# Degree counts and scatters of a two-layer graph network: duplicates merged per tile, scatters in even and odd sets, setup folded into the first stage

## The edit

Duplicates are merged only inside a tile: one comparison block and one product a tile. Tiles of equal `dst` in neighbouring tiles are kept apart in time: windows of 14 tiles send their even tiles, then their odd ones, each odd tile after its two neighbours have landed, with one semaphore a slot; values computed on the chip serialize a window where a run of equal `dst` would reach further than a neighbour. Groups are of seven tiles (ten of 28 placed in the first stage); a wait for landed scatters now counts windows of 14 instead of groups of 5. The setup program is dissolved into the start of the main one. VectorE makes the step vector of one tile in seven (as ±0.5, with a one-hot of 2). In layer 1 the last landings are watched by TensorE instead of by the queue that loads keys, and `weigh(k)` is issued one round earlier.

The core of the diff:

```diff
-    G1, G2 = 5, 8
-    SPARE_ROWS = 2 * G1
+    G1, G2 = 7, 8
+    WT = 2 * G1
+    SPARE_ROWS = WT
...
-    EARLY, PLACED, FIRST_AT, SPACING = 8, 12, 10, 3
-    CHUNKS = 3
+    EARLY, PLACED, FIRST_AT, SPACING = 3, 10, 10, 3
+    CHUNKS = 2
+    NWIN, HT = LIVE // WT, LIVE // 2
...
-        def scatter(pool, g):
-
-            def add(t):
+        EVENS = [WT - 2] + list(range(0, WT - 2, 2))
+        ODDS = [WT - 1] + list(range(1, WT - 1, 2))
+        def through(w):
+
+            return 16 * (w + 2)
+
+        def scatter(pool, w):
+
+            def add(j):
+                t = w * WT + j
                 pool.indirect_dma_start(
                     out=table[:, :], out_offset=bass.IndirectOffsetOnAxis(ap=dest[:, t:t + 1], axis=0),
-                    in_=flat(msgs)[:, t * D:(t + 1) * D], in_offset=None, compute_op=ALU.add).then_inc(s_sent[g % 2], 16)
-
-            first, others = g * G1, [g * G1 + j for j in members(g)][1:]
-            before, landed = s_sent[(g - 1) % 2], 16 * G1 * ((g - 1) // 2 + 1)
-            pool.wait_ge(s_pay, g + 1)
-            pool.wait_ge(s_dest, g + 1)
-            if others:
-                if g > 2:
-                    pool.wait_ge(before, pool.value_load(hold[0:1, g - 1:g], min_val=16 * G1, max_val=16 * G1 * NS))
-                elif g:
-                    pool.wait_ge(before, landed)
+                    in_=flat(msgs)[:, t * D:(t + 1) * D], in_offset=None, compute_op=ALU.add).then_inc(s_sent[j], 16)
+
+            pool.wait_ge(s_pay, 2 * (w + 1))
+            pool.wait_ge(s_dest, 2 * (w + 1))
+            if w:
+                everything = pool.value_load(hold_all[0:1, w:w + 1], min_val=16, max_val=through(NWIN))
+                for j in ODDS:
+                    pool.wait_ge(s_sent[j], everything)
+                    pool.sem_inc(pool_go, 1)
+            preceding = pool.value_load(hold[0:1, w:w + 1], min_val=16, max_val=through(NWIN))
+            for n, j in enumerate(EVENS):
+                if w:
+                    pool.wait_ge(s_sent[j], through(w - 1))
+                if w and j == 0:
+                    pool.wait_ge(s_sent[WT - 1], through(w - 1))
+                if n:
+                    pool.wait_ge(s_sent[EVENS[n - 1]], preceding)
+                    pool.sem_inc(pool_go, 1)
+                add(j)
+            if w:
+                for j in ODDS:
+                    pool.wait_ge(s_sent[j], through(w - 1))
+                pool.sem_inc(s_landed, 1)
+            for n, j in enumerate(ODDS):
+                pool.wait_ge(s_sent[j - 1], through(w))
+                if j + 1 < WT:
+                    pool.wait_ge(s_sent[j + 1], through(w))
+                pool.wait_ge(s_sent[ODDS[n - 1] if n else EVENS[-1]], preceding)
                 pool.sem_inc(pool_go, 1)
-                for t in others:
-                    add(t)
-            if g:
-                pool.wait_ge(before, landed)
-                pool.sem_inc(s_landed, 1)
-            add(first)
-
-        def pairs(same, j, lo, hi):
-
-            base = j * (j + 1) // 2
-            return same[:, (base + lo) * P:(base + hi) * P]
+                add(j)
+
...
-                dve.scalar_tensor_tensor(out=pairs(same[g % len(same)], j, 0, j + 1), in0=keyT[g % 2][:, 0:(j + 1) * P],
-                                         scalar=flat(dst_k)[:, t:t + 1], in1=upto[:, (ORDER - 2 - j) * P:(ORDER - 1) * P],
+                dve.scalar_tensor_tensor(out=block_of(same[g % len(same)], j), in0=keyT[g % 2][:, j * P:(j + 1) * P],
+                                         scalar=flat(dst_k)[:, t:t + 1], in1=upto,
                                          op0=ALU.is_equal, op1=ALU.mult, accum_out=seen[:, t:t + 1]).then_inc(s_same, 1)
...
-            for o in range(n):
-                for j in range(o, n):
-                    t = g * G1 + j
-                    m = nc.tensor.matmul(tot[:, o * D:(o + 1) * D], pairs(same[g % len(same)], j, o, o + 1),
-                                         flat(msgs)[:, t * D:(t + 1) * D], start=(j == o), stop=(j == n - 1))
+            for j in range(n):
+                t = g * G1 + j
+                m = nc.tensor.matmul(tot[:, j * D:(j + 1) * D], block_of(same[g % len(same)], j),
+                                     flat(msgs)[:, t * D:(t + 1) * D], start=True, stop=True)
             m.then_inc(s_tot, 1)
...
-            EARLY_BIG = 2
+            EARLY_BIG = 3
...
-                with nc.Block() as block:
-                    @block.sync
-                    def _(sp):
-                        sp.dma_start(flat(src_i), src_tiles[:, :]).then_inc(indices, 16)
-                        sp.dma_start(flat(dst_i), dst_tiles[:, :]).then_inc(indices, 16)
-                        sp.wait_ge(cleared, 1)
...
-                        sp.wait_ge(params, 16 * N_PARAMS)
-                        sp.wait_ge(emptied, 16 * (1 + -(-beyond.shape[1] // zeros.shape[1])))
...
+            def sync_setup(sp):
+                sp.dma_start(flat(src_i), src_tiles[:, :]).then_inc(indices, 16)
+                for h in range(2):
+                    load_big(sp, 0, 0, h)
+                sp.dma_start(flat(dst_i), dst_tiles[:, :]).then_inc(dst_indices, 16)
+                sp.wait_ge(cleared, 1)
+                for j in range(J):
+                    sp.dma_start(WeB[DE * j:DE * (j + 1), D * j:D * (j + 1)], We[:, :]).then_inc(params, 16)
+                    sp.dma_start(beB[0:1, D * j:D * (j + 1)], be.rearrange("(a d) -> a d", a=1)).then_inc(params, 16)
...
+            def gpsimd_setup(pool):
+                pool.memset(WeB[:, :], 0.0).then_inc(cleared, 1)
+                pool.memset(lneps[:, :], EPS).then_inc(const, 1)
+                pool.memset(ones[:, :], 1.0).then_inc(const, 1)
+                pool.memset(ident[:, :], 0.0).then_inc(const, 1)
+                pool.wait_ge(const, 3)
+                pool.affine_select(out=ident[:, :], in_=ident[:, :], compare_op=ALU.not_equal, fill=1.0,
+                                   base=0, pattern=[[-1, P]], channel_multiplier=1).then_inc(const, 1)
+                pool.wait_ge(indices, 16)
...
+            def clear_slots(pool):
+
+                for j in range(WT):
+                    pool.dma_start(table[N + j * P:N + (j + 1) * P, :], zeros[:, 0:D]).then_inc(s_sent[j], 16)
...
+                    sync_setup(sp)
+                    load(0)
+                    for h in range(2):
+                        load_big(sp, 0, 1, h)
+                    sync_empty(sp)
+                    sp.wait_ge(g_xs[0], 16 * J)
+                    for h in range(2):
+                        load_big(sp, 0, 2, h)
+                    for k in range(1, NL):
...
+                    gpsimd_setup(pool)
                     for g in range(NL):
+                        if g == 2:
+                            gpsimd_ramps(pool)
+                            clear_slots(pool)
...
+                            near = (ORDER - 1) * P
+                            dve.scalar_tensor_tensor(out=pair_clash[:, 0:HT - 2], in0=psum[3][0:HT, 0:HT - 2], scalar=bottom[:, 0:1], in1=order[0:HT, near + 2:near + HT],
+                                                     op0=ALU.is_ge, op1=ALU.mult, accum_out=clash[:, 0:1]).then_inc(tile_max, 1)
+                            dve.wait_ge(tile_max, 3)
+                            dve.scalar_tensor_tensor(out=pair_clash[:, :], in0=psum[3][0:HT, 0:LIVE], scalar=bottom[:, 1:2], in1=order[0:HT, near + 2 - HT:near + 2 + HT],
+                                                     op0=ALU.is_ge, op1=ALU.mult, accum_out=clash[:, 1:2]).then_inc(tile_max, 1)
...
+                            dve.tensor_scalar(meets_by[:, :], meets[:, :], 0.0, 16.0, ALU.is_gt, ALU.mult).then_inc(tile_row, 1)
+                            dve.wait_ge(tile_row, 6)
+                            dve.tensor_tensor(hold[:, :], meets_by[:, :], held[:, :], ALU.add).then_inc(tile_row, 1)
+                            dve.scalar_tensor_tensor(out=hold_all[:, :], in0=meets_by[:, :], scalar=-16.0, in1=held[:, :],
+                                                     op0=ALU.add, op1=ALU.add).then_inc(tile_row, 1)
...
+            def by_vector(j):
+                return j == G1 // 2
...
-                    sp.wait_ge(s_landed, sp.value_load(need_1[0:1, k:k + 1], min_val=1, max_val=NS))
-                    sp.dma_start(rows[k % B].rearrange("p c d -> p (c d)"), node_rows(table, k)).then_inc(p1_in[k % B], 16)
+                    sp.wait_ge(s_landed, sp.value_load(need_1[0:1, k:k + 1], min_val=1, max_val=NWIN))
+                    sp.dma_start(rows[k % B].rearrange("p c d -> p (c d)"), node_rows(table, k)).then_inc(rows_in[k % B], 16)
...
-                for g in range(EARLY, NS):
-                    scatter(pool, g)
-                pool.wait_ge(s_sent[(NS - 1) % 2], 16 * (G1 * ((NS - 1) // 2) + len(members(NS - 1))))
+                for w in range(EARLY, NWIN):
+                    scatter(pool, w)
+                for j in range(WT):
```

(186 more changed lines are left out.)

241 lines of the change are left out of this document (85 added, 156 removed).

## What the kernel has to compute

```python
h = relu(layernorm(x))
# layer 0 (GIN): messages to dst, then two products, each with a batch norm over all nodes
messages = h[src] + relu(edge_attr @ We + be)
agg = segment_sum(messages, dst, num_segments=100000)
h = (1 + epsilon) * h + agg
h = relu(batchnorm(h @ W1 + b1, g1, beta1))
h = relu(batchnorm(h @ W2 + b2, g2, beta2))
x = x + h
# layer 1 (GCN): degrees counted over src
h = relu(layernorm(x))
deg = segment_sum(ones, src, num_segments=100000)
inv = where(deg > 0, rsqrt(deg), 0)
agg = segment_sum((inv[src] * inv[dst])[:, None] * h[dst], src, num_segments=100000)
x = x + agg @ W.T + b
```

## The kernel as it stood

| | |
|---|---|
| time, median of 3 (lowest to highest) | 1816.06 us (1816.0 to 1817.5) |
| the profiled execution: its own time, and the span of its trace | 1817.33 us, 1815.6 us |
| busy: TensorE, VectorE, ScalarE, GpSimd | 74%, 71%, 64%, 67% |
| DMA, mean over the span | 250 GB/s |
| granted TensorE clock, mean | 0.916 of full speed |

### One profiled run, no edit

How to read it: one execution, slowest core, us unless ns; L and a number is a source line. 1 busy time by engine, 2 the same in 40 slices (tenths; PEclk the granted TensorE clock), 3 DMA queues, 4 the chain that set the end, 5 groups by cost and what they waited for, 6 DMA issues and landing times.

```text
span 1815.6 us, 25715 instructions
## 1 busy us (share of the span) xinstructions
PE 1348.4 (74%) x6474; PEld 845.5 (47%) x6474; DVE 1290.5 (71%) x4725; ACT 1165.4 (64%) x2008; POOL 1213.9 (67%) x1005
## 2 busy tenths in 40 slices
PE   2745565649999999997999988777777676767760
PEld 0123333326678555554444444344334566666660
DVE  5999999977676645454777755454545999999960
ACT  3999999998964767775777666555555344444430
POOL 6666666656888887677675005657673588888887
PEclk9986666659999999999999999999999799999995
DMA  6999999974557999987866499999999466556553
GB/s 217 366 353 344 340 345 338 310 217 72 71 93 190 348 347 350 325 317 284 238 208 202 154 409 403 396 407 404 404 404 383 128 89 93 93 91 94 88 68 33
DMA packets 198072, 454.49 MB, mean 250 GB/s; under 512 B 45040, under 2 KB 96896, under 8 KB 191700
## 3 DMA queue, kind: packets, MB, share of 16 engines
q1 hardware_dynamic: 120670, 399.87, 60.3%
q0 software_dynamic: 75264, 52.35, 19.9%
q10 hardware_dynamic: 2016, 0.92, 0.2%
HBM read 285.58 MB, written 167.44 MB: 250 GB/s over the span
## 4 chain that ended last, share of the span: by engine, by line
DMA 24%; DVE 17%; PE 15%; POOL 9%; issue 6%; ACT 3%; SPq 1%; POOLq 0%; ACTq 0%; DVEq 0%
DMA work<-y_feature_major 10%; PE psum L1138 9%; DMA out_dram<-big 6%; POOL out_dram L206 6%; DMA rows<-out_dram 4%; DMA out_dram<-big,places 3%; PE psum L1028 2%; DVE work L1358 2%; DVE m_st L1311 2%; POOL out_dram L1277 2%; DVE rows L1358 2%; DVE work L1307 2%; DVE work L1345 2%; DVE rows L1345 2%; PE psum L985 2%
## 5 line engine op out<-in xcount | busy, mean ns | idle before, releaser
L206 POOL DMA_INDIRECT out_dram<-big,places x196 | 317.9, 1622 | 111.7 <-issue 81.0
L1265 POOL DMA_INDIRECT big<-out_dram,dst_i x196 | 200.3, 1022 | 240.0 <-issue 210.1
L1277 POOL DMA_INDIRECT out_dram<-big,places x196 | 311.6, 1590 | 72.4 <-issue 51.3
L1454 PE MATMUL psum<-work,w 128*128 128x512 f32 x392 | 200.8, 637 | 90.3 <-ACT work L1398 90.1
L507 POOL DMA_INDIRECT big<-in_x_dram,src_i x196 | 192.4, 982 | 99.2 <-issue 65.0
L732 POOL DMA_INDIRECT norm<-inv_sqrt_degree,src_i x196 | 185.1, 945 | 70.9 <-issue 64.8
L1286 DVE TENSOR_SCALAR work<-work,cols 128x1024 f32<-128x1024 f32 x98 | 74.7, 762 | 183.7 <-ACT work L1406 183.6
L1028 PE MATMUL psum<-work,w 128*128 128x512 f32 x392 | 184.4, 593 | 0.2 <-ACT work L1079 0.2
L1398 ACT ACTIVATE work<-work,bn_t,bn_s 128x1024 f32<-128x1024 f32 x66 | 81.8, 1240 | 152.5 <-DMA work<-y_feature_major 149.4
L1138 PE MATMUL psum<-work,w 128*128 128x512 f32 x392 | 170.7, 598 | 8.2 <-ACT work L1128 8.2
L620 ACT ACTIVATE big<-big,n_nm,n_rs 128x128 f32<-128x128 f32 x400 | 156.3, 484 | 0.0
(11 more groups left out here) (194 smaller groups left out, 3100.7 us busy)
## 6 DMA issues: line engine op xcount, KB each, us to landing
work<-y_feature_major SPq DMA_DIRECT2D x132, 512.0 KB, 6.6
rows<-out_dram SPq DMA_DIRECT2D x98, 512.0 KB, 6.2
rows<-in_x_dram SPq DMA_DIRECT2D x98, 512.0 KB, 12.0
out_dram<-big SPq DMA_DIRECT2D x73, 528.0 KB, 14.1
y_feature_major<-work SPq DMA_DIRECT2D x66, 512.0 KB, 5.2
big<-in_x_dram SPq DMA_DIRECT2D x50, 512.0 KB, 7.6
n_x<-in_x_dram SPq DMA_DIRECT2D x48, 512.0 KB, 7.7
out_dram<-big SPq DMA_DIRECT2D x24, 1024.0 KB, 5.8
```

What stands on the lines that cost most here:

```text
L206: pool.indirect_dma_start(out=table[:, :], out_offset=bass.IndirectOffsetOnAxis(ap=dest[:, t:t + 1], axis=0), in_=flat(msgs)[:, t * D:(t + ...
L1265: pool.indirect_dma_start(out=edge_rows[:, g * J + j, :], out_offset=None, in_=out[:, :], in_offset=bass.IndirectOffsetOnAxis(ap=dst_i[:, ...
L1277: pool.indirect_dma_start(out=out[:, :], out_offset=bass.IndirectOffsetOnAxis(ap=dest[:, n:n + 1], axis=0), in_=edge_rows[:, n, :], in_off ...
L1454: m = nc.tensor.matmul(psum[u % 2][:, h * BANK:(h + 1) * BANK], w2[:, :], feats[u % 2][:, h * BANK:(h + 1) * BANK], start=True, stop=True)
```

## A guess before measuring

VectorE and DMA were taken to bound the first stage, TensorE and then ScalarE the second. Terms 12 + 8 + 30 - 5 + 5 = 50 us less gave 1766 us, range 1732 to 1797.

## Timing with the edit

New time over old: 0.9698, so faster.

The kernel takes 1761.53 us (median of 4, 1758.79 to 1763.48) against 1816.03 us before: a ratio of 0.9698, 95% interval 0.9684 to 0.9712, some 55 us faster. The span of the profiled execution went from 1815.6 to 1761.7 us.

A forecast was written before the change was run, and what follows sets the result against it.

The forecast's parts named there:

- The second stage: Merging and counting stage: merging products fall to a third, about 65 us less, then ScalarE bounds; first pass 30 us earlier.
- The setup program: Start of the kernel: some 17 us of transfers are missing in the first 45 us; loads started at once regain 12 us.
- VectorE's lighter first stage: First stage, 100 to 300 us: narrower comparisons take about 18 us off VectorE; with DMA at 0.97, 8 us counted.
- The scatters: GpSimd's scatters before the first pass: they hardly quicken, and more waits in the program cost about 5 us.
- strongest way to a slower kernel: Scatters slow from 2.0 to 2.6 us, last lands near 830 us, first pass waits: about 1830 us; slower overall given 0.05.
- Layer 1: Layer 1, where scatters need 1.59 us each back to back: they begin one round earlier, 5 us less.

## Afterwards

### Why the prediction was right

It gave 1766 us and the kernel takes 1761.5, by the mechanism that it named for the largest term. That the sum came so near is luck in part: two terms are off by 18 and 14.5 us, in opposite directions.

The main cause: in the second stage, where duplicates are merged and degrees counted, TensorE has a third of the merging products (94.9 us to 32.9), with VectorE and ScalarE lightened beside it, and the first pass over the table starts 47.9 us sooner behind the first stage. With the products issued three times over the changed kernel took 1799.1 us, which gives back 37.6 of the 55 us; with longer comparisons and all step vectors on ScalarE as well it took 1802.0 us and gives back 40. The second stage is then still 7.4 us shorter than before, up to 6.5 of which are products that the tripling leaves out. So the stage's gain is products, with comparisons and step vectors making room for it, and nothing shows for the scatters beyond the few us by which runs differ.

**The second stage, said to give 30 us, gave 48.** This is a mis-sized term. The prediction set ScalarE as the next bound and was right there: with all step vectors on ScalarE again the kernel took 1773.1 us, 11.6 more. But it counted less than half of what TensorE sheds, without working out how short ScalarE would let the stage become: its 88.4 us of step vectors and 18.0 us of copied sums would fit into some 106 us (an estimate), and the stage came down to 119.8. Before, TensorE did 71.5 us of counts and 94.9 us of products, and when the counts were done (at 530 us) it went on with almost nothing but products, 19.9 of 20 us from 540 us on; after, it is 76.7 and 32.9 us, so the sum fell by 57 us, and 48 arrived. These are the counts before, the stretch from 540 us on, and the counts after:

```profile
L977 PE MATMUL psum<-rows 128*128 128x396 f16 x392 | 71.5, 339 | 1.7 <-DVE rows L895 1.7
```

```profile
540.00:560.00 20.00, 19.91 (x179) 19.68 (x178) 18.80 (x73) 5.83 (x8) 17.25 (x10) 1.00 0.66 132
```

```profile
L1071 PE MATMUL psum<-rows 128*128 128x398 f16 x392 | 76.7, 340 | 2.3 <-DVE rows L986 1.7
```

The three savings hold each other up: the kernel before with a third of the products alone took 1805.4 us, only 12 us less, since ScalarE was then full (20.00 of 20 us) and behind it VectorE's wide comparisons; and in the changed kernel 35 us more of comparisons cost 14 us (12.5 at the first load of the first pass). From 433 to 493 us the changed kernel has TensorE busy for 59.5, ScalarE for 60.0 and VectorE for 51.0 of 60 us. The Trainium skill (Perfetto Trace Analysis, "Identifying the Most-Contended Engine") says to work first on the engine of highest occupancy, and to judge how much TensorE has left by its weight loads or its share of the peak rate, not by its matmul time. The traces agree on the second point (with all step vectors on ScalarE the matmuls fill 58.6 of 60 us again, while the weight loads fall from 35.7 to 27.9 us). On the first they leave it open: in the kernel before, from 440 to 520 us, it would by the weight loads name ScalarE (73.5 of 80 us) ahead of TensorE (53.3 of 80 us), and no run relieves ScalarE alone in the kernel before.

**The setup program, said to give 12 us, gave nothing, and VectorE's lighter first stage, said to give 8, gave 9; together 6.7.** The first step held: the first store of the first stage came 13.6 us sooner, and the first 45 us moved 276 GB/s instead of 217, about half of what was missing against the 342 of later. By the second store 7.0 of the 13.6 us were left (40.05 us instead of 47.05). VectorE stood 3.8 us there for gathered rows and ScalarE 6.3 us for VectorE; whether that is the cause was not tested. The rest was lost in something that the prediction passed over: the new ranges of tiles go back and forth between TensorE and VectorE, and TensorE stood 28.2 us at one of their waits with the next edge features behind it in its program (the wait ended at 56.6 us, the features ran at 57.0), so that ScalarE waited 10.2 us for those. At the tenth store the changed kernel was 2.5 us behind. With these steps moved one round later ScalarE's wait was 0.7 us, the tenth store came 6.4 us ahead of before, and the kernel took 1753.0 us. The comparisons all lie behind the tenth store (the first at 111.8 us before, 114.8 after), and from there to the last store the stage took 296.9 us before and 287.6 after, 9.2 less, although VectorE shed less than forecast: 33.4 us for 60 comparisons before, 20.0 us for 70 after, 13 us instead of 18.

**The scatters, said to cost 5 us, cost nothing that shows.** One took 1558 ns on average in the later stretch instead of 1625, with 14.3 us of waits for landings instead of 14.7; from the first start to the last they took 412.0 us instead of 427.8, some 2.1 us from one to the next. The first pass took 3.0 us longer (273.1 us), but with the same scatters and the products issued three times over it took 270.5 us, about the 270.1 of before the change; so the 3 us go with the earlier start and not with the waits. The prediction's strongest way to a slower kernel, a scatter slowed from 2.0 to 2.6 us by the extra waits, did not happen: in the program a tile is issued at least six places behind the neighbour that it waits for.

**Layer 1, said to give 5 us by weighing one round earlier, gave nothing that shows.** Its first scatter starts 18.1 us behind the last store of the third pass before and 17.8 us after (1412.4 to 1430.5 us, 1359.9 to 1377.7), in both behind the last gather on the same queue (started at 1424.0 and 1370.4 us), for which GpSimd waits 5.5 and 6.4 us; and from the first scatter to the last it is 376.9 and 375.8 us. So the last gather holds the start, and from there the scatters go at the same rate (1590 ns each before, 1599 after); no run tested more.

The chain of waits of the profile misled on one point, and the prediction did well not to follow it: it ran through the scatters of the second stage, yet in the changed kernel, with the scatters at nearly the same times, the tripled products alone moved the first pass by 39 us, and in the kernel before a third of the products moved it 12.7 us forward, with the last scatter at 725.2 us instead of 727.1.

### What to carry to other kernels

Where three engines take turns on one stage, price the work shed on the bounding engine, then ask at once what the next two have left: a saving on one alone may bring a third of what it brings together with the others. A chain that passes through a queue of scatters is a claim to be tested by adding work elsewhere. And when setup is folded into a running stage, look in every engine's program for a new wait that stands ahead of work others need.

### What the runs showed of the hardware

A comparison's time in the kernel before, by its width:

```profile
L254 DVE SCALAR_TENSOR_TENSOR work<-rows,dst_k,order 128x640 f32<-128x640 int32 x27 | 23.7, 879 | 0.0
...
L254 DVE SCALAR_TENSOR_TENSOR work<-rows,dst_k,order 128x128 f32<-128x128 int32 x28 | 9.7, 346 | 1.6 <-DMA rows<-in_dst_dram 1.6
```

From one tile (128 columns, 346 ns) to five (640 columns, 879 ns) that is about 1.04 ns a column and 213 ns whatever the width. The mean of 611 ns at three tiles wide fits that, and so do the 279 ns of the added comparisons of 64 columns. The Trainium skill (VectorE: DVE Perf Modes, "The TRN2 errata — SBUF-src ops pay a fixed extra latency per instruction") says that VectorE operations that read SBUF carry a fixed extra cost each; the trace agrees that there is one, with 213 ns by these two widths. So after the change a third of the columns cost 56% of the time (344 ns instead of 611).
